# First block of x, wk and wv: plain fp32 loads on the SyncE queue with casts on DVE and ACT, in place of casting loads on Pool's queue

### Which function is being tuned?

```python
x = layernorm(x + attn(x, W_q, W_k, W_v, W_o))
x = layernorm(x + ffn(x, W0, bias0, W1, bias1))
# attn: K = rope(x @ W_k), V = x @ W_v, Q = rope(x @ W_q)
#       softmax(Q K^T / sqrt(128)) V @ W_o
```

### Which lines change?

The 27 loads of block 0 go to the SyncE queue, as fp32, into eight groups of staging tiles (12 KB per partition each, 4 KB for each of x, wv and wk) that lie where other tiles come later. DVE casts the x and the wk of each piece to bf16, ACT the wv. V matmuls wait for the casts of x and wv, K matmuls for that of wk. ACT runs one small Exp before its casts. Pool waits until the sixth piece of the first block has landed and then loads x of block 1; before x of block 2 (some staging lies in its place) it waits for all casts. The loads of idn, b0f, ctab and stab stand behind the 27 loads on SyncE's queue, and the wait ahead of ctab is gone.

```diff
+    STG = (164, 176, 188, 32, 44, 96, 108, 128)
+    stg = [[at(f"stg{w}{i}", [128, 2, B], F32, o + 4 * k) for k, w in enumerate(("x", "wv", "wk"))]
+           for i, o in enumerate(STG)]
@@ pe, block 0
-                            e.wait_ge(d_in0[i], 48)
+                            e.wait_ge(cast_d, 2 * i + 1)
+                            e.wait_ge(cast_a, i + 1)
...
+                if b == 0:
+                    for i, (c0, _) in enumerate(CH0):
+                        if c0 == dc:
+                            e.wait_ge(cast_d, 2 * i + 2)
                 for g in range(G):
@@ act
+        e.wait_ge(consts, 2)
+        SC.activation(lnv[:, 0:1], eps.ap(), AF.Exp).then_inc(a_warm, 1)
+        for i, (dc, n) in enumerate(CH0):
+            e.wait_ge(d_in0[i], 48)
+            SC.activation(wvs[:, dc:dc + n, :], stg[dc // 2][1][:, dc % 2:dc % 2 + n, :], AF.Copy).then_inc(cast_a, 1)
@@ dve
+        for i, (dc, n) in enumerate(CH0):
+            e.wait_ge(d_in0[i], 48)
+            DV.tensor_copy(xq[:, dc:dc + n, 0:B], stg[dc // 2][0][:, dc % 2:dc % 2 + n, :]).then_inc(cast_d, 1)
+            DV.tensor_copy(wks[:, dc:dc + n, :], stg[dc // 2][2][:, dc % 2:dc % 2 + n, :]).then_inc(cast_d, 1)
@@ pool
-        for i, (dc, n) in enumerate(CH0):
-            GP.dma_start(out=xq[:, dc:dc + n, 0:B], in_=rows(xT, dc, n, 0, B)).then_inc(d_in0[i], 16)
-            GP.dma_start(out=wvs[:, dc:dc + n, :], in_=rows(wv, dc, n, 0, GW)).then_inc(d_in0[i], 16)
-            GP.dma_start(out=wks[:, dc:dc + n, :], in_=rows(wk, dc, n, 0, GW)).then_inc(d_in0[i], 16)
+        e.wait_ge(d_in0[5], 48)
         for b in range(1, 4):
             dst, lo = (xq, b * B) if b < 2 else (xo, (b - 2) * B)
+            if b == 2:
+                e.wait_ge(cast_d, 2 * len(CH0))
+                e.wait_ge(cast_a, len(CH0))
             for i in range(4):
@@ sp
+        for i, (dc, n) in enumerate(CH0):
+            for k, (src, w) in enumerate(((xT, B), (wv, GW), (wk, GW))):
+                SY.dma_start(out=stg[dc // 2][k][:, dc % 2:dc % 2 + n, :],
+                             in_=rows(src, dc, n, 0, w)).then_inc(d_in0[i], 16)
         SY.dma_start(out=idn.ap(), in_=idnd).then_inc(d_id, 16)
         SY.dma_start(out=b0fm.ap(), in_=b0f).then_inc(d_b0, 16)
-        e.wait_ge(d_in0[4], 48)
         SY.dma_start(out=ct.ap(), in_=ctabd).then_inc(d_ct, 16)
```

More of the change, by code:

```diff
@@ L114, in build_program @@
     d_in0 = [sem(f"d_in0_{i}") for i in range(len(CH0))]
+    cast_d, cast_a, a_warm = sem("cast_d"), sem("cast_a"), sem("a_warm")
     d_x = [[sem(f"d_x{b}_{i}") for i in range(4)] for b in range(1, 4)]
@@ L513, in dve, with rows @@
                                      ALU.subtract, ALU.mult).then_inc(o_dve, 1)
+    def rows(src, dc, n, lo, hi):
+        return src[dc * 128:(dc + n) * 128, lo:hi].rearrange("(a p) c -> p a c", p=128)
     def pool(e):
         GP = nc.gpsimd
-        def rows(src, dc, n, lo, hi):
-            return src[dc * 128:(dc + n) * 128, lo:hi].rearrange("(a p) c -> p a c", p=128)
-        for i, (dc, n) in enumerate(CH0):
-            GP.dma_start(out=xq[:, dc:dc + n, 0:B], in_=rows(xT, dc, n, 0, B)).then_inc(d_in0[i], 16)
-            GP.dma_start(out=wvs[:, dc:dc + n, :], in_=rows(wv, dc, n, 0, GW)).then_inc(d_in0[i], 16)
-            GP.dma_start(out=wks[:, dc:dc + n, :], in_=rows(wk, dc, n, 0, GW)).then_inc(d_in0[i], 16)
+        e.wait_ge(d_in0[5], 48)
         for b in range(1, 4):
             dst, lo = (xq, b * B) if b < 2 else (xo, (b - 2) * B)
+            if b == 2:
+                e.wait_ge(cast_d, 2 * len(CH0))
+                e.wait_ge(cast_a, len(CH0))
             for i in range(4):
```

### What does the profiler show before the change?

How to read it: one execution, slowest core, us unless ns; L and a number is a source line. 1 busy time by engine, 2 the same in 40 slices (tenths; PEclk the granted TensorE clock), 3 DMA queues, 4 the chain that set the end, 5 groups by cost and what they waited for, 6 DMA issues and landing times.

```text
span 1534.9 us, 18529 instructions; the slowest of 8 cores (1531.2 to 1534.9 us)
## 1 busy us (share of the span) xinstructions
PE 1484.8 (97%) x6912; PEld 668.3 (44%) x6912; DVE 627.7 (41%) x658; ACT 427.5 (28%) x475; POOL 338.3 (22%) x283
## 2 busy tenths in 40 slices
PE   5799999999999899999999999999999999999997
PEld 2344444444444345544444444444444444444443
DVE  0244899999999635403103103103013013022057
ACT  0011787787777404620010010010110100100122
POOL 7000565555554500370100100100100100001000
PEclk9999999999999999999999999999999999999999
DMA  9960235101111790364480570660850940921513
GB/s 141 164 94 15 55 56 79 32 15 28 29 42 32 177 176 2 70 104 74 64 143 13 83 137 1 105 115 1 124 95 1 146 74 2 167 51 23 87 65 155
DMA packets 42389, 116.59 MB, mean 76 GB/s; under 512 B 4032, under 2 KB 16320, under 8 KB 41152
## 3 DMA queue, kind: packets, MB, share of 16 engines
q0 software_dynamic: 38128, 96.48, 39.6%
q1 hardware_dynamic: 4176, 18.94, 3.5%
HBM read 203.49 MB, written 8.39 MB: 138 GB/s over the span
## 4 chain that ended last, share of the span: by engine, by line
PE 81%; issue 7%; DVE 4%; ACT 4%; DMA 2%; POOL 1%; ACTq 0%; DVEq 0%; POOLq 0%
PE ps L318 26%; PE ps L302 25%; PE ps L254 7%; PE ps L228 4%; PE ps L187 4%; PE ps L289 4%; PE ps L202 3%; PE ps L144 3%; PE ps L148 3%; DMA wks<-wk 2%; ACT P L338 2%; DVE att L455 1%; DVE r L507 1%; DVE stt L474 1%; ACT lnd L395 1%
## 5 line engine op out<-in xcount | busy, mean ns | idle before, releaser
L318 PE MATMUL ps<-w1s,dg 128*128 128x512 bf16 x2048 | 444.3, 379 | 1.5 <-DVE r L507 1.2
L507 DVE TENSOR_TENSOR r<-r,ps 128x1024 f32<-128x1024 f32 x128 | 156.1, 1220 | 692.9 <-PE ps L318 692.9
L302 PE MATMUL ps<-x1T,w0s 128*128 128x512 bf16 x1792 | 387.9, 379 | 0.0
L318 PEld LDWEIGHTS ps<-w1s,dg 128*128 128x128 bf16 x2048 | 199.9, 98 | 244.6 <-issue 4.3
L338 ACT ACTIVATE P<-ps 128x1024 bf16<-128x1024 f32 x256 | 261.2, 1023 | 78.6 <-PE ps L202 71.5
L302 PEld LDWEIGHTS ps<-x1T,w0s 128*128 128x128 bf16 x1792 | 175.3, 98 | 211.4
L384 ACT ACTIVATE dg<-ps,b0fm 128x1024 bf16<-128x1024 f32 x56 | 62.4, 1114 | 711.6 <-PE ps L302 711.6
L450 DVE TENSOR_TENSOR accD<-accD,P 128x1024 f32<-128x1024 f32 x64 | 186.6, 2916 | 10.2 <-ACT P L338 4.0
L228 PE MATMUL ps<-P,kv 128*128 128x512 bf16 x512 | 152.2, 379 | 8.9 <-DVE att L455 8.0
L538 POOL TENSOR_TENSOR accP<-P,P 128x1024 f32<-128x1024 bf16 x32 | 92.8, 2900 | 278.0 <-ACT P L338 142.8
L202 PE MATMUL ps<-qr,kv 128*128 128x512 bf16 x512 | 152.1, 379 | 1.5 <-ACT P L338 1.3
(11 more groups left out here) (66 smaller groups left out, 826.8 us busy)
## 6 DMA issues: line engine op xcount, KB each, us to landing
w0s<-w POOLq DMA_DIRECT2D x64, 512.0 KB, 14.2
w1s<-w POOLq DMA_DIRECT2D x64, 512.0 KB, 18.4
wqs<-wq POOLq DMA_DIRECT2D x16, 512.0 KB, 5.3
r<-xn SPq DMA_DIRECT2D x8, 1024.0 KB, 8.6
out<-r SPq DMA_DIRECT2D x16, 512.0 KB, 3.0
xo<-xT POOLq DMA_DIRECT2D x8, 512.0 KB, 57.0
woA<-wo POOLq DMA_DIRECT2D x16, 256.0 KB, 5.9
woB<-wo POOLq DMA_DIRECT2D x8, 512.0 KB, 23.4
```

The source lines that it names most:

```text
L302: mm = T.matmul(bank(2 * (c % 2) + hq), w0s[c][:, dc, :], x1T[:, dc, hq * B:(hq + 1) * B], start=dc == 0, stop=dc == DC - 1)
L318: mm = T.matmul(bank(4 + 2 * dh + nb), dg[c][:, t * 128:(t + 1) * 128], w1s[c][:, o:o + B], start=c == 0, stop=c == NCK - 1)
L507: DV.tensor_add(half, half, PT[2 + dh].ap()).then_inc(f2_add, 1)
```

### How fast was the old version?

| | |
|---|---|
| median of 3 runs | 1537.46 us (1537.22 to 1537.82) |
| the profiled execution's own time | 1536.94 us |
| its span on the slowest core | 1534.9 us (cores 1531.2 to 1534.9) |
| TensorE busy | 1484.8 us, 97% of the span |
| DVE, ACT, Pool busy | 41%, 28%, 22% |
| granted TensorE clock, mean by core | 0.992 to 0.996 |

### Faster or slower?

The kernel needs nearly the same time, 0.35% more.

The changed kernel takes 1543.03 us (median of 9 runs), the kernel before 1537.46 us beside it; the ratio is 1.0035, with a 95% interval of 1.0024 to 1.0046. The change costs about 5.4 us. Two of the nine runs after and one of the nine before, in which the cores of a die had a lower clock and the time was over 1.5% longer, are left out of the ratio.

What follows compares the result with a forecast made beforehand. DMA was taken to bound the start: 3 us start, 36 us of block 0 and 7 us of mixing land it at 46 us, so block 1 starts near 52 us, 8 us earlier; expected 1528 us, range 1519 to 1535.

Steps and rivals of the forecast that it cites:

- its own sum: Start of block 1 on TensorE: near 52 us in place of 59.64, 8 us earlier, reaching the end whole.
- the sum that put the last landing at 46 us: Block 0's loads: start at 3 us, 36 us of transfer, and 7 us of block 1's x in between.
- The reason given for the gain: Load order: x of later blocks lands among block 0 today; afterwards only block 1's x can mix, behind six of nine pieces.
- DMA bounds the start, and an earlier start of block 1 reaches the end: Kernel start: DMA-bound, block 1 starts at 59.64 us; matmuls then run nearly without a gap, 97% of the span.
- 7 of the 13 us of block 1's x come in between: Queue sharing during block 0: of block 1's x (2.1 MB, 13 us), 7 us land before block 0's last piece.
- The hardware queue pays 2.8 us per MB, so the block takes 36 us: Block 0's transfer: 12.6 MB on the hardware queue takes about 36 us, against 40 us on the casting queue.
- The first matmul starts at 6 or 7 us: Start of block 0: the first matmul, waiting until 9.66 us behind Pool's issues, can start at 6 or 7 us.
- 1.5 us of casts and a tail of 4.4 us behind the last landing: Between last landing and block 1: about 1.5 us of casts, plus the 4.4 us tail that exists today.
- Blocks 2 and 3 land during block 1: Later x loads: blocks 2 and 3 wait for the casts, but have 27 us of block 1's matmuls to land in.
- The strongest way to slower: 2 KB fp32 packets at the casting queue's per-written-byte cost: block 0 79 us, time about 1567 us; slower overall 0.06.
- a small gain of 1 to 2 us should the hardware queue lose: Queue sharing: if the hardware queue loses, last landing at 52 us and only 1 to 2 us gained.
- The rival, that plain loads are the worse ones: Follow-up experiments' rival on block 0: plain loads are slow by themselves, through the queue or its 2 KB packets; no chance given.

### Why was the prediction wrong?

The forecast was 1528 us, 9 us faster (its own sum gives 8 us); the kernel became about 5 us slower. The main cause: while the last pieces of the first block (12.6 MB of x, wv and wk, in nine pieces) are loaded, the x of block 1 (the next 512 positions), now on another queue, gets every second packet of the DMA engines, so that the last piece lands at 55.9 to 59.9 us by core where it was 51.7 to 55.3. With Pool's loads held back until the last piece had landed, and nothing else changed, it landed at 46.0 to 49.5 us, and the kernel took 1535.5 us in place of 1543.0.

The step that failed is the sum that put the last landing at 46 us: 39 us for the first block alone (3 of start, 36 of transfer) and 7 for the x of block 1 that mixes in. The reason given for the gain, that less of that x could now mix in, had the wrong sign: on core 4 it was 0.9 MB before and 1.7 MB after. The four kernels that were run show the sizes (when the last piece had landed, us, mean of the eight cores of one profiled execution each; with plain loads taken from the start of its cast on ACT):

| first block | x of block 1 can mix in | held back until the last piece |
|---|---|---|
| casting loads on Pool's queue | 53.2 (kernel before) | 50.9 |
| plain loads on SyncE's queue | 57.6 (changed kernel) | 47.8 |

So the first block alone took 47.8 us (with most of the rotary tables, which the sum left out) and not 39, and the mixing 9.8 us and not 7. The plain loads by themselves gained 3.1 us. The mixing had cost 2.3 us in the kernel before, so it lost 7.5, and the last landing came 4.4 us later.

Point by point, on core 4:

- DMA bounds the start, and an earlier start of block 1 reaches the end: right, with the sign turned. Block 1 started 6.2 us later, and the span grew by 5.6 us.
- 7 of the 13 us of block 1's x come in between: too little. Of its 2.1 MB, 1.72 MB landed ahead of the last piece, with 3.4 MB read. At the 308 GB/s of the stretch before the mixing, that is 11 us (the table above gives 9.8 as a mean of the cores). Another 0.65 MB of the hardware queue's traffic up to then is mostly the rotary tables, 2 us that the sum didn't have (in the kernel before, they too had landed ahead of the last piece).
- The hardware queue pays 2.8 us per MB, so the block takes 36 us: mis-sized, by more than any other term. That price came from stores and loads with 4 and 8 KB rows, and from an average over the whole kernel. The 2 KB packets of this load, read by all eight cores at once, moved 7.09 MB in 23 us, 3.2 us per MB, so 41 us for 12.6 MB. The casting queue's 40 us is for reading the same fp32 bytes: it writes half, but reads all. From 8 to 31 us it wrote 161 GB/s (mean of the eight cores), so read 321, and the plain loads 322. Plain loads were no cheaper at the memory.
- The first matmul starts at 6 or 7 us: it started at 9.5 us, against 9.66. The first piece landed and was cast only from 8.7 us on. By 8 us the engines had moved 0.93 MB, which at 308 GB/s is a start at 5 us and not at 3.
- The new sum, 5 + 41 + 11 + 2, is 59 us, and 58.9 was measured; the forecast was 46.
- 1.5 us of casts and a tail of 4.4 us behind the last landing: measured 6.9 us in place of 5.9. The last pieces came 8.5 and 11.6 us apart, TensorE sat idle for 5 us, and it did most of the last piece at the lower clock level (granted clock 0.67 and 0.76 in the stretches from 50 to 70 us, where it had been 1.00).
- Blocks 2 and 3 land during block 1: right; no wait for them shows.
- The strongest way to slower (79 us, if the hardware queue paid the other queue's price per written byte): not what happened. The kernel lost by sharing, which the forecast had named only as a small gain of 1 to 2 us should the hardware queue lose.

What the order before gave for nothing: with one queue, block 1's x stood behind block 0 and little of it came in ahead (by 55.3 us 7.17 MB of that queue had landed, 6.3 of them block 0). Nothing ordered the two queues, and after Pool's wait for six of the nine pieces the x of block 1 came in with 2.5 MB of block 0 still to land. Those 2.5 MB then took 21 us. Without that wait the kernel took 1545.2 us, so the wait for six pieces helped by 2 us only.

The rival, that plain loads are the worse ones, falls: with block 1's x held back in both, plain loads took 1535.5 us and casting loads 1540.3. But holding back has its own price. With plain loads, half of the cores then waited 2.6 to 3.9 us for block 1's x, on core 0 with matmuls at the lower clock behind (1.86 us for four in place of 1.03), so that order gave no clear gain over the kernel before (ratio 0.999, 0.998 to 1.0); with casting loads it was a loss (1540.3 against 1537.4). With 4 KB packets, which nearly doubled what the hardware queue gets for each turn, the changed kernel took 1534.9 us, 0.2% faster than before.

The Trainium skill ("DMA: Bandwidth & Descriptors", section "Queues, rings and completion order") says that each DMA engine goes round between the queues that have work, a packet at a time. The trace agrees: 472 packets of one queue and 470 of the other in 6 us, and 347 and 347 with larger packets. The Trainium skill ("HBM Reference", section "Specifications (TRN2)") gives two neighbouring cores one memory domain, with about 358 GB/s for each when both stream. The 322 GB/s measured with 2 KB packets, and 339 with 4 KB (mean of the eight cores, 8 to 31 us), lie below that; that the late core is always one of each pair fits it, but no run here had one core alone.

What stays open: why one core of each pair is late (which one changes from run to run, and with 4 KB packets the last pieces landed within 1.3 us on all eight), and how much of the step from 322 to 339 GB/s is the packet and how much the place of the data in memory, which changed with it.

### What carries over to other kernels?

Loads moved to a second queue lose their order against the first: count every byte of the other queues that can land ahead of the last needed piece, and expect an equal number of packets, as here (1727 and 1723), not a fair share of the need. Take a casting load's price by what it reads (here 321 GB/s against 322 of plain loads), and take the price of a load from rows with the same packet size and all cores at work. Holding the later loads back frees the first block, but the next load then starts cold, so larger packets for the urgent queue can be worth as much as a wait (1534.9 and 1535.5 us).

### What was unexpected of the hardware?

- A 2 KB plain packet and a casting packet that reads 2 KB and writes 1 KB took turns one for one (472 and 470 in 6 us), and held the engines for about as long (54.9% and 51.9%).
- With the later loads held back, one core of each pair got its last piece at 46.0 to 46.7 us and the other at 49.0 to 49.5 us (start of the last casts, by core), and this lead grew to 4 to 7 us at block 2. Which core of the pair leads changes from run to run.
- The hardware queue's first piece, issued from 1.06 us on, was cast only from 8.7 us on (core 4).
